# Reordering VectorE's batch step: reciprocal first, output wait behind the statistics

## The chip, the cores and the metric

The kernel runs on one core of a Trainium2 chip. TensorE (matmuls into PSUM), VectorE, ScalarE and GpSimd (element-wise work) and SyncE (here the engine that issues every DMA) each run their own instruction stream in order and meet through semaphores. The metric is the device time of one execution in microseconds; the profile comes from one execution of its own.

## The reference

A gated cross-attention block and a quantised feed-forward block over 64 batches of 256 tokens by 256 features, with 120 context keys per batch and 16 heads. Cut to what matters:

```python
x = x + tanh(g_xattn) * attention(layernorm(x), ctx, ctx)   # 16 heads of 16
x = x + tanh(g_ffn) * ffn_quantised(layernorm(x))           # 256 -> 1024 -> 256

P = softmax(q @ k.T * scale);  O = P @ v                    # per head
attention = concat(O) @ Wo + bo
# ffn: activations rounded to 8 bits with one scale from the maximum over everything,
# weights rounded to 8 bits per channel
```

## The kernel before

The kernel has two phases. The first, which holds all edited lines, does layer norm, attention, the residual, and the statistics of the second layer norm, batch by batch, and stores the sum to DRAM. The second reads it back and does the feed-forward block; its quantisation needs a maximum over all batches, so it begins when the first has ended.

The first phase is a software pipeline written out by hand. `batches` runs a function `step(i, r, turn)` on every engine, for `i` from -2 to 68, where `r` is `i` modulo 4; the middle steps are a hardware loop. In one step each engine works on several batches at once: on VectorE, statistics of batch `i + 2`, score maxima of batch `i`, the reciprocal of the softmax denominators of batch `i - 3`, and the residual of batch `i - 4`. `exists(i, n)` says whether batch `i + n` is there. Each engine's order within a step is the order of the lines; semaphores that count batches tie the engines together.

The path of one batch's attention output goes as follows. The value product on TensorE also sums the softmax weights (a column of ones beside the values), ScalarE copies both to `od` (`heads_kept`), and SyncE gathers the denominators into `den_c` (`denominators`, at the end of its step). In the next step VectorE inverts them (`reciprocal_sums`, after `den_landed`), SyncE saves the result to `r_dram` (`reciprocals_saved`), moves the odd heads (`odd_heads_moved`), spreads the keys of another batch (`keys_low_spread`, four DMAs) and, when the save has landed, reads the reciprocals back repeated over the rows (`reciprocals_spread`, two DMAs into `r_rows`). GpSimd multiplies (`normalised_output`, L472, tile `o_f`). ScalarE rounds `o_f` to the high half `o_hi` (`o_high`, L611), GpSimd subtracts to get the low half `o_lo` (`o_low`, L476), and at the end of its step TensorE multiplies both with `Wo` (`output`, 12 matmuls on lines 725 to 727 through the helper `split_product`) and raises `op_done`. In the next step VectorE adds that product from PSUM to `xres` (`residual`, L1045), which also takes row maxima into `x2_max`; `top_kept` (L1056) copies these, and `residual_statistics` (L1052) takes the mean and variance statistics, after which SyncE stores `xres`.

What sets the order around the change: TensorE's first scores of a step wait for `x2_done`, since they write the PSUM bank that the residual reads. GpSimd's `rstd` and first normalisation of batch `i + 2` wait for VectorE's `aggregate` and stand ahead of `normalised_output` in its queue. Odd and even steps differ. Keys and context are worked on in pairs of batches: `keys_low` (VectorE, L1011, tile `k_lo_n`) and the key product run in even steps, and in odd steps SyncE issues eight DMAs of `keys_high_spread`, ScalarE runs `context_high` at its end and GpSimd `context_low` (L465, tile `ctxT_lo`) between `o_f` and `o_lo`. The maxima (L1027, tile `m_neg`) are eight per step; `keys_low` and `queries_low` come behind the fourth and `inputs_low` (L992) behind the sixth. At step 64 VectorE also quantises a weight matrix.

Of the kernel before, what the change touches and what calls it, by code (L numbers as in the profile page):

```python
# [31 lines left out]
QT = SEQ // P  # L32
# [20 lines left out]
def build(nc, x, ctx_in, g_xattn, g_ffn, wq, bq, wk, bk, wv, bv, wo, bo, w1, b1, w2, b2, out):  # L53
# [8 lines left out]
    with keep:  # L62
# [165 lines left out]
        def halved(r, turn, n):  # L228

            return turn * 2 + (r + n) // 2  # L230
# [18 lines left out]
        def exists(b, n):  # L249

            return not isinstance(b, int) or 0 <= b + n < BATCH
# [716 lines left out]
        def _(dve):  # L968
# [11 lines left out]
            def statistics(b, r, turn, par):  # L980
                dve.wait_ge(x_loaded[r], 16 * turn + 16)
                for t in range(QT):
                    dve.bn_stats(ln1_bn[:, par, t], x_t[:, r, t]).then_inc(ln1_bn_t, 1)
# [55 lines left out]
            def reciprocal_sums(b, par, nth):  # L1039
                dve.wait_ge(den_landed[par], 16 * nth + 16)  # L1040
                dve.reciprocal(rden_c[:, par, :], den_c[:, par, :]).then_inc(rden_b, 1)  # L1041

            def residual(b, r):
                for t in range(QT):
                    last = dve.tensor_tensor_reduce(xres[:, r, t], bank[B_OP][:, t * D:(t + 1) * D], xres[:, r, t], 1.0, LOWEST,  # L1045
                                                    ALU.add, ALU.max, x2_max[:, r, t:t + 1])
                last.then_inc(x2_done, 1)
# [14 lines left out]

            def step(i, r, turn):
                par = r % 2
                if exists(i, -4):
                    dve.wait_ge(xres_ready, i - 3)
                    dve.wait_ge(op_done, i - 3)
                if exists(i, -3):
                    reciprocal_sums(i - 3, 1 - par, halved(r, turn, -3))
                if exists(i, -4):  # L1070
                    residual(i - 4, r)
                if exists(i, 2):
                    statistics(i + 2, slot(r, 2), turned(r, turn, 2), par)
                if exists(i, 2):
                    dve.wait_ge(ln1_bn_t, QT * i + 3 * QT)
                if exists(i, -4):
                    top_kept(i - 4, r)
                if exists(i, 2):
                    aggregate(i + 2, par)
                if exists(i, -4):  # L1080
                    residual_statistics(i - 4, r)
                if isinstance(i, int) and i == 1:
                    dve.wait_ge(tanhs, 2)
# [155 lines left out]
```

## Time and profile before

| | |
|---|---|
| three runs | 1658.43, 1658.78 (median) and 1663.2 us |
| the profiled execution | 1657.5 us, span 1655.7 us |
| busy share of the span | TensorE 79%, VectorE 65%, ScalarE 63%, GpSimd 39% |
| first phase, steady part (94.8 to 1123.5 us) | granted clock of TensorE 0.89; VectorE busy 623 of 1029 us |
| first phase, last steps (1139.7 to 1234.1 us) | granted clock 0.77; VectorE busy 39.5 of 94.4 us |
| second phase (1234.1 to 1655.7 us) | granted clock 0.96; VectorE busy 351 of 422 us |

No engine is busy throughout in the first phase, so the shares do not say what bounds it; the idle times and who ended them do. In the rows below, a line of the page names the code line, the engine, the operation and its tiles, then busy time and mean duration, then the idle time of the engine just before it and what ended most of that. A timeline row has the start, the duration, the engine and line, the operation, and in brackets the idle time before it and its releaser. SPq is SyncE's DMA queue, PE is TensorE, DVE VectorE, ACT ScalarE and POOL GpSimd.

### The profile page before, as it was taken

How to read it: one execution, taken by the hardware profiler on the slowest of the kernel's cores; microseconds unless marked ns; L12 is line 12 of the kernel's file. 1: busy time of each engine (PE TensorE's matmuls, PEld its weight loads, DVE VectorE, ACT ScalarE, POOL GpSimd, SP SyncE). 2: the span in 40 equal slices, each digit the busy share in tenths (PEclk: the TensorE clock that was granted, in tenths of full speed). 3: DMA queues.
4: the chain of work that ended last, by engine and by line, in shares of the span. 5: the costliest groups of instructions: out<-in, count | busy, mean ns of one | idle time of the engine just before them, and what ended most of it. 6: DMA issues, size and time to landing. Idle time of an engine off the chain costs nothing.

```text
span 1655.7 us, 31460 instructions
## 1 busy us (share of the span) xinstructions
PE 1305.4 (79%) x9594; PEld 992.8 (60%) x9640; DVE 1077.5 (65%) x2203; ACT 1047.9 (63%) x1742; POOL 653.1 (39%) x724
## 2 busy tenths in 40 slices
PE   4787877887778788787788787878735888899998
PEld 3666666666656666665566666667522444466665
DVE  3765565666555666665556566655525999788887
ACT  4665666666666666665666666665525666577776
POOL 5334333333343333333433333333218876133332
PEclk9998899889988988999889889998857999999999
DMA  3222223222322232223222322232113332144444
GB/s 96 77 76 78 71 78 92 71 75 79 85 77 70 77 93 70 75 81 84 77 70 78 92 70 75 82 90 84 56 54 113 115 102 88 41 138 152 152 152 153
DMA packets 155145, 146.60 MB, mean 89 GB/s; under 512 B 41952, under 2 KB 142560, under 8 KB 155104
## 3 DMA queue, kind: packets, MB, share of 16 engines
q1 hardware_dynamic: 155104, 146.08, 29.9%
q8 instruction: 22, 0.36, 0.1%
q14 instruction: 19, 0.16, 0.0%
HBM read 78.39 MB, written 34.60 MB: 68 GB/s over the span
## 4 chain that ended last, share of the span: by engine, by line
issue 33%; PE 24%; POOL 15%; DMA 9%; SPq 8%; DVE 8%; ACT 2%; POOLq 1%; DVEq 0%; ACTq 0%
PE psum L912 9%; DMA r_rows<-r_dram 6%; PE psum L941 6%; SPq L325 4%; POOL o_f L472 4%; DVE acc_max L1139 4%; PE psum L725 3%; POOL o_lo L476 3%; PE psum L727 2%; PE psum L726 2%; POOL xres L442 2%; DMA x_dram<-xres 2%; POOL xn L460 2%; DVE rden_c L1041 1%; POOL ln_rs L452 1%
## 5 line engine op out<-in xcount | busy, mean ns | idle before, releaser
L1027 DVE TENSOR_REDUCE m_neg<-psum 128x4 f32<-128x480 f32 x512 | 324.3, 654 | 100.7 <-PE psum L805 93.1
L598 ACT ACTIVATE probs<-psum 120x512 f32<-120x512 f32 x512 | 290.2, 592 | 22.1 <-PE psum L835 10.6
L834 PE MATMUL psum<-q_pair,kh_hi 128*120 128x256 f32 x1024 | 282.0, 297 | 3.2 <-DVE x_max L1045 1.3
L725 PE MATMUL psum<-w_hi,o_hi 128*128 128x256 f32 x256 | 97.0, 379 | 234.7 <-POOL o_lo L476 234.5
L912 PE MATMUL psum<-xqT,w1q 128*128 (+1 forms) x978 | 249.1, 383 | 26.6 <-DVE acc_max L1139 18.4
L835 PE MATMUL psum<-q_max,kh_lo 80*120 80x256 f32 x1024 | 269.5, 284 | 0.0
L472 POOL TENSOR_TENSOR o_f<-od,r_rows 128x512 f32<-128x512 f32 x64 | 81.2, 1269 | 389.6 <-DMA r_rows<-r_dram 282.6
L834 PEld LDWEIGHTS psum<-q_pair,kh_hi 128*120 128x120 f32 x1024 | 188.2, 184 | 61.2 <-ACT probs L598 42.0
L725 PEld LDWEIGHTS psum<-w_hi,o_hi 128*128 128x128 f32 x256 | 66.1, 258 | 249.3 <-issue 188.4
L713 ACT ACTIVATE h_i<-psum,hid_bias,hid_scale 128x512 int16<-128x512 f32 x256 | 178.4, 779 | 55.3 <-PE psum L912 45.4
L805 PE MATMUL psum<-kh_hi,q_pair 128*128 128x480 f32 x512 | 203.5, 398 | 12.4 <-DVE m_neg L1027 12.3
L617 ACT ACTIVATE q_max<-psum 16x1024 fp32r<-16x1024 f32 x64 | 64.9, 1013 | 227.3 <-PE psum L814 227.3
L835 PEld LDWEIGHTS psum<-q_max,kh_lo 80*120 80x120 f32 x1024 | 188.5, 184 | 8.3
L1041 DVE RECIPROCAL rden_c<-den_c 64x64 f32<-64x64 f32 x64 | 34.9, 545 | 218.5 <-PE psum L727 215.1
L912 PEld LDWEIGHTS psum<-xqT,w1q 128*128 128x128 bf16 x1024 | 92.2, 98 | 130.6 <-DVE acc_max L1139 29.1
L1139 DVE TENSOR_REDUCE acc_max<-psum 128x1024 f32 (+1 forms) x128 | 151.0, 1222 | 23.6 <-PE psum L912 18.4
L562 ACT ACTIVATE q_pair<-psum,bq_c 64x256 fp32r<-64x256 f32 x256 | 120.3, 470 | 51.9 <-PE psum L727 49.4
L849 PE MATMUL psum<-probs,v_one 120*32 120x256 f32 x2048 | 137.9, 387 | 0.0
L539 POOL TENSOR_TENSOR x_t<-x_t,out_bias 128x1024 f32<-128x1024 f32 x32 | 76.3, 2387 | 153.6 <-DMA x_t<-x_dram 146.7
L941 PE MATMUL psum<-w2q,h_q 128*128 128x256 bf16 x1024 | 127.2, 273 | 0.7 <-DVE h_q L1178 0.7
L1000 DVE SCALAR_TENSOR_TENSOR q_pair<-psum,bq_c,q_pair 64x256 fp32r<-64x256 f32 x256 | 123.7, 483 | 5.1 <-ACT q_pair L562 0.2
L941 PEld LDWEIGHTS psum<-w2q,h_q 128*128 128x128 bf16 x1024 | 100.0, 98 | 32.6 <-DVE h_q L1178 1.4
(149 smaller groups left out, 2876.3 us busy)
## 6 DMA issues: line engine op xcount, KB each, us to landing
x_t<-x_dram SPq DMA_DIRECT2D x64, 512.0 KB, 4.2
x_t<-in_x SPq DMA_DIRECT2D x64, 256.0 KB, 4.3
r_rows<-r_dram SPq DMA_DIRECT2D x128, 128.0 KB
x_dram<-xres SPq DMA_DIRECT2D x64, 256.0 KB, 5.0
out<-y_t SPq DMA_DIRECT2D x32, 512.0 KB, 3.2
kh_hi<-k_hi_n SPq DMA_DIRECT2D x256, 60.0 KB, 2.8
od<-od SPq DMA_DIRECT2D x64, 128.0 KB, 2.0
ctx_t<-in_ctx SPq DMA_DIRECT2D x32, 240.0 KB, 5.4
```

What stands on the lines that cost most here:

```text
L472: pool.tensor_tensor(o_f[:], od[:, par, 0], r_rows[:, par], ALU.mult).then_inc(norm_done, 1)
L598: act.activation(probs[0:KEYS, c, hl:hl + 2], bank[B_ST[p % 2]][0:KEYS].rearrange("k (e s) -> k e s", e=2), ACT.Exp, scale=SCALE).then_inc ...
L713: last = act.activation(h_i[:, k, i], bank[2 * (k % 2) + i], ACT.Relu, bias=hid_bias[:, f:f + 1], scale=hid_scale[:, f:f + 1])
L725: pe.matmul(dst, left[0], right[0], start=first, stop=False)
L805: pe.matmul(bank[B_S[u % 2]][:, 0:HH * KEYS].rearrange("p (j k) -> p j k", j=HH), q_pair[:, r, c, h, t * P:(t + 1) * P], kh_hi[:, r // 2, ...
L834: pe.matmul(dst, kh_hi[:, r // 2, h, j, r % 2, c], q_pair[:, r, c, h], start=True, stop=False)
L835: last = pe.matmul(dst, kh_lo[0:HALF + HEADS, par, h, j, c], q_max[0:HALF + HEADS, par, c, h], start=False, stop=True)
L849: last = pe.matmul(bank[B_O[c]][ROWS * j:ROWS * (j + 1), g * SEQ:(g + 1) * SEQ], v_one[0:KEYS, r, c * HC + 2 * j + g].rearrange("k d o -> ...
L912: last = pe.matmul(bank[banks + i], w1q[:, c, f * P:(f + 1) * P], xqT[:, c, bass.ds(g * GROUP, GROUP)], start=(c == 0), stop=(c == CH - 1))
L941: last = pe.matmul(bank[4 + t][:, 0:D], h_q[:, r, f, t * P:(t + 1) * P], w2q[:, f], start=(f == 0), stop=(f == FC - 1))
L1027: dve.tensor_reduce(m_neg[:, par, t, h:h + 4], bank[B_S[u % 2]][:, 0:HH * KEYS].rearrange("p (h k) -> p h k", h=HH), AX.X, ALU.max, negate ...
L1139: dve.tensor_reduce(acc_max[:, 2 * k:2 * k + 2, bass.ds(g, 1)], psum[:, b0:b0 + 2], AX.X, ALU.max).then_inc(f1_max_p, 1)
```

## The change

On VectorE only, in `step`. The reciprocal of batch `i - 3` moves to the head of the step, ahead of the waits for `xres_ready` and `op_done`. The statistics of batch `i + 2`, and the wait for their end, come next, ahead of the same two waits. Behind these come `top_kept`, now of batch `i - 5` instead of `i - 4` (the maxima that the step before left, whose slot in the ring of four is `slot(r, -1)`), `aggregate`, and then `residual` with `residual_statistics` right behind it. Everything below (weights, maxima and the rest) and every other engine is as it was.

```diff
             def step(i, r, turn):
                 par = r % 2
+                if exists(i, -3):
+                    reciprocal_sums(i - 3, 1 - par, halved(r, turn, -3))
+                if exists(i, 2):
+                    statistics(i + 2, slot(r, 2), turned(r, turn, 2), par)
+                    dve.wait_ge(ln1_bn_t, QT * i + 3 * QT)
                 if exists(i, -4):
                     dve.wait_ge(xres_ready, i - 3)
                     dve.wait_ge(op_done, i - 3)
-                if exists(i, -3):
-                    reciprocal_sums(i - 3, 1 - par, halved(r, turn, -3))
-                if exists(i, -4):
-                    residual(i - 4, r)
-                if exists(i, 2):
-                    statistics(i + 2, slot(r, 2), turned(r, turn, 2), par)
-                if exists(i, 2):
-                    dve.wait_ge(ln1_bn_t, QT * i + 3 * QT)
-                if exists(i, -4):
-                    top_kept(i - 4, r)
+                if exists(i, -5):
+                    top_kept(i - 5, slot(r, -1))
                 if exists(i, 2):
                     aggregate(i + 2, par)
                 if exists(i, -4):
+                    residual(i - 4, r)
                     residual_statistics(i - 4, r)
```

## Rows read from the trace of the kernel before

**Rows 1.** The page's costliest groups: the first matmul of the output product.

```profile
L725 PE MATMUL psum<-w_hi,o_hi 128*128 128x256 f32 x256 | 97.0, 379 | 234.7 <-POOL o_lo L476 234.5
```

**Rows 2.** Timeline of VectorE, one even step, one odd step, the next start.

```profile
618.51 0.84 DVE L1011 SCALAR_TENSOR_TENSOR k_lo_n<-psum,bk_c,k_hi_n 128x240 fp32r<-128x240 f32 x2 [1.71 <-ACT k_hi_n L576]
...
623.26 1.21 DVE L1027 TENSOR_REDUCE m_neg<-psum 128x4 f32<-128x480 f32 x2
624.95 0.55 DVE L1041 RECIPROCAL rden_c<-den_c 64x64 f32<-64x64 f32 x1 [0.47 <-PE psum L727]
...
626.05 0.74 DVE L983 BATCH_NORM_STATS2 ln_bn<-x_t 128x6 f32<-128x256 f32 x2
...
638.55 1.21 DVE L1027 TENSOR_REDUCE m_neg<-psum 128x4 f32<-128x480 f32 x2
645.50 0.54 DVE L1041 RECIPROCAL rden_c<-den_c 64x64 f32<-64x64 f32 x1 [5.74 <-PE psum L727]
```

**Rows 3.** Timeline of SyncE's DMA queue in the same odd step.

```profile
629.45 1.20 SPq L345 DMA_DIRECT2D r_rows<-r_dram  x2
...
637.34 0.61 SPq L331 DMA_DIRECT2D den_c<-od  x1
```

**Rows 4.** Timeline of GpSimd in the same odd step.

```profile
635.50 1.26 POOL L472 TENSOR_TENSOR o_f<-od,r_rows 128x512 f32<-128x512 f32 x1 [5.58 <-DMA r_rows<-r_dram]
639.94 1.20 POOL L465 TENSOR_TENSOR ctxT_lo<-ctx_t,ctxT_hi 128x480 fp32r<-128x480 f32 x1 [3.18 <-ACT ctxT_hi L556]
```

**Rows 5.** Timeline of ScalarE: that odd step, then an even step of the long kind.

```profile
636.80 0.63 ACT L611 ACTIVATE o_hi<-o_f 128x512 fp32r<-128x512 f32 x1 [2.56 <-POOL o_f L472]
...
694.99 0.63 ACT L611 ACTIVATE o_hi<-o_f 128x512 fp32r<-128x512 f32 x1 [1.66 <-POOL o_f L472]
```

**Rows 6.** Timeline of TensorE in that odd step: first scores, then the output product.

```profile
626.91 0.28 PE L834 MATMUL psum<-q_pair,kh_hi 128*120 128x256 f32 x1
...
642.49 0.58 PE L725 MATMUL psum<-w_hi,o_hi 128*128 128x256 f32 x1 [6.78 <-POOL o_lo L476]
```

**Rows 7.** Timeline of VectorE, other even steps: the first, a long one, the last.

```profile
103.78 0.84 DVE L1011 SCALAR_TENSOR_TENSOR k_lo_n<-psum,bk_c,k_hi_n 128x240 fp32r<-128x240 f32 x2 [1.53 <-ACT k_hi_n L576]
...
110.41 0.54 DVE L1041 RECIPROCAL rden_c<-den_c 64x64 f32<-64x64 f32 x1 [0.67 <-POOL xres L442]
...
699.01 0.55 DVE L1041 RECIPROCAL rden_c<-den_c 64x64 f32<-64x64 f32 x1 [1.05 <-PE psum L727]
...
1133.44 0.84 DVE L1011 SCALAR_TENSOR_TENSOR k_lo_n<-psum,bk_c,k_hi_n 128x240 fp32r<-128x240 f32 x2 [1.53 <-ACT k_hi_n L576]
...
1139.73 0.55 DVE L1041 RECIPROCAL rden_c<-den_c 64x64 f32<-64x64 f32 x1 [0.34 <-issue]
```

**Rows 8.** DMA issues by line: size, median us from issue to landing.

```profile
r_dram<-rden_c SPq DMA_DIRECT2D x64, 16.0 KB, 1.7
```

**Rows 9.** Timeline of TensorE: output products after two idle times.

```profile
1171.51 0.58 PE L725 MATMUL psum<-w_hi,o_hi 128*128 128x256 f32 x1 [3.49 <-POOL o_lo L476]
...
1188.73 0.39 PE L725 MATMUL psum<-w_hi,o_hi 128*128 128x256 f32 x1 [2.22 <-POOL o_lo L476]
```

**Rows 10.** GpSimd's additions of L442, all 64: duration ns min/median/max, first and last start.

```profile
L442 POOL TENSOR_TENSOR xres<-x_t,bo_b x64: 1267/1279/1655, 46.2 to 1188.6; 128x512 f32<-128x512 f32 x64
```

**Rows 11.** Timeline of VectorE beside the longest of them.

```profile
46.03 0.68 DVE L1086 TENSOR_TENSOR w_lo<-w_raw,w_hi 128x512 fp32r<-128x512 f32 x1
```

**Rows 12.** Timeline of VectorE: the last five reciprocals.

```profile
1156.84 0.54 DVE L1041 RECIPROCAL rden_c<-den_c 64x64 f32<-64x64 f32 x1 [2.08 <-issue]
...
1174.53 0.55 DVE L1041 RECIPROCAL rden_c<-den_c 64x64 f32<-64x64 f32 x1 [5.82 <-PE psum L727]
...
1190.52 0.54 DVE L1041 RECIPROCAL rden_c<-den_c 64x64 f32<-64x64 f32 x1 [3.31 <-PE psum L727]
...
1205.23 0.55 DVE L1041 RECIPROCAL rden_c<-den_c 64x64 f32<-64x64 f32 x1 [6.50 <-PE psum L727]
...
1219.82 0.54 DVE L1041 RECIPROCAL rden_c<-den_c 64x64 f32<-64x64 f32 x1 [12.56 <-PE psum L727]
```

## Prediction

> **What bounds the kernel now.** I read the page first, then the waits of the first phase, then the timeline of one pair of batch steps engine by engine, then the end of that phase. The first phase (64 batches in a software pipeline, to about 1234 us) is where every edited line lies; the 421 us behind it hold none of them and stay as they are.
>
> TensorE's costliest idle group is the first matmul of the output product, 234.7 us, nearly all behind `o_lo` on GpSimd [rows 1]. So TensorE stands and waits for the normalised output. That output hangs on a loop: VectorE inverts the denominators, SyncE sends them out through memory and spreads them (`r_rows`), GpSimd multiplies (`o_f`), ScalarE and GpSimd split it (`o_hi`, `o_lo`), TensorE multiplies, and before the change VectorE may invert the next batch only after that product. The steps come in two kinds, and the sum needs them apart.
>
> The odd step, 624.95 to 645.50 in the example: the reciprocal runs at 624.95 [rows 2], the two `r_rows` issues go out at 629.45 behind the key copies in the same queue [rows 3], `o_f` starts at 635.50 after 5.58 us of waiting for `r_rows` [rows 4], ScalarE had waited 2.56 us for it [rows 5], GpSimd does `ctxT_lo` and `o_lo`, and TensorE, idle for 6.78 us, starts the output at 642.49 [rows 6]. Every engine in it waits for the next link, so this step is the chain from its reciprocal: 20.55 us long. TensorE alone would have been ready 6.8 us sooner, ScalarE 2.6.
>
> The even step, which ends at 624.95: VectorE's tail decides. From `k_lo_n` at 618.51 it works almost without a gap to the end of the last maxima at 623.26 + 1.21 = 624.47, 5.96 us, and then waits 0.47 us for the output product before it may invert [rows 2]. In about half of the even steps the wait is 1.05 us, as at 699.01 [rows 7], because ScalarE had itself waited for `o_f` (1.66 us at 694.99 [rows 5]) and was late for everything behind it.
>
> **The change part by part.** The instructions stay the same, about a dozen per step; only their order on VectorE and the place of two waits change.
>
> The reciprocal ahead of the output wait. In the odd step it saves the wait at its head: the reciprocal can start when the maxima end. (The denominators are long there: they are sent at the end of the step before.) In the even step the reciprocal leaves its place at 645.50 and goes to where VectorE becomes free, 638.55 + 1.21 = 639.76, a wait of 5.74 us that goes [rows 2]. Its denominators are issued at 637.34 [rows 3]; with some 2 us to land (a 16 KB transfer of the same queue takes 1.7 [rows 8]) they arrive at about 639.4, so they may hold it a few tenths, which costs nothing, because the even step's chain is not what ends last: `o_f` would be ready 5 us before ScalarE asks for it. What this does buy is the ScalarE wait of the long kind of even step, up to 1.66 us [rows 5]. What is late next there is VectorE's own tail from `k_lo_n`.
>
> So the price of an even step is read from `k_lo_n` to the next reciprocal. Of 29 such stretches the first is 110.41 - 103.78 = 6.63, the last 1139.73 - 1133.44 = 6.29 [rows 7], the longest 7.85, the mean 6.77. After the change each should be the gapless 5.96 less the 0.1 by which an unheld instruction overlaps its predecessor, 5.87. That is 0.90 a pair, 29 x 0.90 = 26 us. Bounds: the last stretch with its 6.29 would give 0.42 (12 us); above, the longest with its 7.85 would give 1.98 (57 us). I take 26, the mean of all rows.
>
> The odd step itself keeps its 20.6: its links run in the same order. TensorE's idle stretch there shrinks from 6.78 to about 5.9; idles down to 3.49 us are followed by matmuls at the lower clock (the first lasts 0.58 us), and one of 2.22 is not (0.39) [rows 9], so it still starts the output at 1.2 GHz.
>
> The statistics ahead of the output wait, and the wait for them directly behind: 0.74 us [rows 2] that now lie in VectorE's idle stretch in the even step. The copy of the maxima, one batch late, and the aggregate come before the residual, the residual's statistics directly behind it with a wait for its end, 0.1 to 0.2 us. Nothing queued behind these on VectorE is the bound: the first maxima of either step wait for TensorE or start with it. What can be late is the residual, since TensorE's next first scores overwrite the bank it reads. In the odd step it ended at about 626.1, where the statistics start [rows 2]; now it starts 0.5 sooner but has 0.74 + 0.16 of statistics and some 0.3 of copy and aggregate in front of it: 626.8, against 626.91 when TensorE issues those scores [rows 6]. Cover of 0.1 us; where it is gone, a few tenths fall on a TensorE that idles 5.9 us later in that step, so nothing. The aggregate reaches GpSimd 1 us sooner; GpSimd then waits for `r_rows` anyway. On SyncE the saves, the spreads and the key copies of even steps leave 5 us sooner, and then it waits in the store for the residual's statistics, as early as it could go.
>
> The extra load on GpSimd. In odd steps `ctxT_lo` and `o_lo` (639.94 on, [rows 4]) had VectorE idle beside them; now the reciprocal and the statistics run there, and both GpSimd operations are links of the chain. The trace has one collision: the GpSimd addition of 1.28 us median took 1.66 once [rows 10], beside a VectorE subtraction of two SBUF tensors at 46.03 [rows 11]. So the cost is between 0 and 0.38 us an odd step by that row, and 1.28 if the reciprocal and statistics shut GpSimd out altogether; I take 0, as the statistics already run beside GpSimd's small operations without lengthening them. The Trainium skill, SBUF — State Buffer, section "Who interferes with whom", says that VectorE disturbs GpSimd when it has two SBUF inputs (or runs in a two-port mode) and does not with a single one; the row at 46.20 agrees with the first half, and the moved operations have a single SBUF input. By that rule the cost is 0; without the exemption the sum would be 11 us worse.
>
> The end of the phase. In its last steps little other work is left, and the loop itself is the time: reciprocals at 1156.84, 1174.53, 1190.52, 1205.23 and 1219.82, with VectorE idle 2.08, 5.82, 3.31, 6.50 and 12.56 before them [rows 12]. With the loop cut: the first goes at 1156.84 - 2.08 - 0.4 (carried in), so about 2.5 sooner; its output, no longer behind 3.49 us of idle TensorE but about 1.3, runs at 2.4 GHz (its 12 matmuls start 0.12 us apart instead of 0.21, 1.1 less) and ends 3.7 sooner. The second has 5.82 + 0.4 to gain: 6.3, and so has its output. The third follows its maxima, which TensorE's quicker start advances by 3.7 to 4.8, plus its own 3.31: 8.0, its output 9.1 with the clock. The fourth follows the quantised weights, 1205.23 - 6.50, which move with the second output (6.3): 12.8. The last follows the third output (9.1) by way of its denominators, sent after ScalarE's last copy: with 2 us to land it goes at about 1200, 19.6 sooner, and the rest of its loop stays. So the phase ends 20 us sooner here, 19.5 without the 0.4 counted already. Bounds: 12.6, if only the last wait goes, and 30.3, the sum of the five waits.
>
> Sum: the profiled execution took 1657.5 (span 1655.7 and 1.8 around it). 1657.5 - 26 - 19.5 = 1612. The median shown is 1.3 above that execution, so 1613.
>
> **The rivals.** (1) Only the end gains: the odd step's chain is not led by its reciprocal, but `r_rows` lands when something else in the queue lets it. For it: 4.85 us from the end of the second issue, 630.65, to `o_f`. Against: SyncE waited for nothing but the reciprocal. Time 1658.8 - 20 = 1639. (2) The collision on GpSimd: 29 odd steps at 0.38 give 11 us, 1624; at 1.28, 37 us, 1650. For it: the one long row [rows 10]; against: its partner [rows 11] had two SBUF inputs. (3) TensorE's clock stays up through the odd step's shorter idle time: the output's 12 matmuls save 1.1 us and the 12 query matmuls behind them as much, 29 x 2.2 = 64 us more, 1549. Against: the fall after 3.49 us of idling [rows 9]. (4) The other side: the late residual. The first scores of the odd step wait for it; each 0.1 us that it slides beyond 626.91 moves TensorE, ScalarE and VectorE in that step. ScalarE's slack before `o_f` is 2.56 - 0.9 = 1.7, so it costs time from a slide of 1.8 us, and outweighs the gain of 46 us from 1.8 + 46 / 29 = 3.4; at 4.5 it would be 1658.8 - 46 + 29 x 2.7 = 1691. Against: I find a slide of 0.7 in all. (5) It does not do what it says: the denominators land so late that they take the place of the output wait at both kinds of step. They would need 8 us to land, against 1.7 [rows 8]. Time 1658.
>
> **How the numbers follow.** Forecast 0.71, (1) 0.07, (2) 0.08, (3) 0.06, (4) 0.04, (5) 0.04. The forecast's own range goes about half way to each of its bounds (12 to 57 for the steps, 12.6 to 30.3 for the end, which need not fall together): 1592 to 1630. Reaching to (1), 1590 to 1642 leaves out (3), (4), (5) and the far end of (2). What a measurement can tell from no change is 0.3%, 5 us. Faster by more: 0.92; within: 0.04, case (5); slower: 0.04, case (4).
>
> **What would show it.** VectorE's waits for the output product ahead of the reciprocal vanish, and a wait of some 3 to 5 us turns up in even steps ahead of the copy or residual. The stretch from `k_lo_n` to the next reciprocal is 5.9 in every even step, ScalarE's wait for `o_f` is gone in even steps and 1.5 to 2 in odd ones, odd steps last 20.6, and TensorE's idle group before the output falls from 235 to about 190. The last five reciprocals follow the one before at 15, 14, 14, 10 and 8 us instead of 17, 18, 16, 15 and 15. A `ctxT_lo` or `o_lo` longer than 1.3 us would show (2); first scores waiting for `x2_done`, (4). Odd steps longer than 21 us would make the prediction wrong.

## The result and the profile after

The changed kernel took 1615.6 us (median of three, 1615.38 to 1622.37) against 1658.78: the ratio is 0.974, 95% interval 0.971 to 0.978. The forecast was 1613. The profile below is of the execution of 1622.37 us (span 1620.6), so its differences from the profile before add up to 35 us, not to the 43 of the medians.

Two distances place the time. From the third reciprocal to the 59th (28 pairs of steps) it was 1139.73 - 110.41 = 1029.32 us before [rows 7] and is 1119.34 - 111.67 = 1007.67 now: 36.76 us a pair against 35.99. From that reciprocal to the first row of the second phase it was 96.05 (its row stood at 1235.78) and is 1201.48 - 1119.34 = 82.14. So the steps gave 21.7 us and the end of the phase 13.9; the start lost 1.3. The second phase is as long as it was, within 1 us.

Timeline of VectorE in the changed kernel: the end of an even step, one odd step, the start of the next even step (start, duration, engine and line, operation, in brackets the idle time before it and its releaser):

```profile
610.77 0.84 DVE L1011 SCALAR_TENSOR_TENSOR k_lo_n<-psum,bk_c,k_hi_n 128x240 fp32r<-128x240 f32 x2 [1.71 <-ACT k_hi_n L576]
...
615.51 1.21 DVE L1027 TENSOR_REDUCE m_neg<-psum 128x4 f32<-128x480 f32 x2
616.64 0.53 DVE L1041 RECIPROCAL rden_c<-den_c 64x64 f32<-64x64 f32 x1
617.10 0.68 DVE L983 BATCH_NORM_STATS2 ln_bn<-x_t 128x6 f32<-128x256 f32 x2
618.10 0.17 DVE L1056 COPY ln_max<-x_max 128x2 f32 x1 [0.32 <-DVE ln_bn L983]
...
631.46 0.53 DVE L1041 RECIPROCAL rden_c<-den_c 64x64 f32<-64x64 f32 x1
...
637.38 0.17 DVE L1056 COPY ln_max<-x_max 128x2 f32 x1 [4.78 <-PE psum L727]
```

Neither reciprocal has a wait ahead of it, where [rows 2] had 0.47 and 5.74 us. The wait for the output product has not gone away in the even step: it stands behind the reciprocal and the statistics now, ahead of the copy (4.78 us), where the reciprocal is no longer queued behind it. From `k_lo_n` to the reciprocal it is 616.64 - 610.77 = 5.87, and so in each of the 29 even steps.

The odd step is still a chain of waits, one row from each engine's timeline in the same stretch: SyncE's queue, GpSimd, ScalarE, TensorE.

```profile
621.13 1.20 SPq L345 DMA_DIRECT2D r_rows<-r_dram  x2
```

```profile
627.27 1.27 POOL L472 TENSOR_TENSOR o_f<-od,r_rows 128x512 f32<-128x512 f32 x1 [6.17 <-DMA r_rows<-r_dram]
631.72 1.20 POOL L465 TENSOR_TENSOR ctxT_lo<-ctx_t,ctxT_hi 128x480 fp32r<-128x480 f32 x1 [3.18 <-ACT ctxT_hi L556]
632.88 1.26 POOL L476 TENSOR_TENSOR o_lo<-o_f,o_hi 128x512 fp32r<-128x512 f32 x1
```

```profile
612.79 0.63 ACT L611 ACTIVATE o_hi<-o_f 128x512 fp32r<-128x512 f32 x1
...
628.58 0.63 ACT L611 ACTIVATE o_hi<-o_f 128x512 fp32r<-128x512 f32 x1 [1.99 <-POOL o_f L472]
```

```profile
634.26 0.58 PE L725 MATMUL psum<-w_hi,o_hi 128*128 128x256 f32 x1 [6.22 <-POOL o_lo L476]
```

The reads go out 4.49 us after the reciprocal (4.50 before, by [rows 2, 3]); ScalarE still waits for `o_f` in the odd step, 1.99 where [rows 5] had 2.56, and no longer in the even one; TensorE still idles 6.22 us (6.78 in [rows 6]) and its first matmul still takes 0.58 us. The page's two groups of TensorE that the prediction looked at:

```profile
L834 PE MATMUL psum<-q_pair,kh_hi 128*120 128x256 f32 x1024 | 282.5, 297 | 2.4 <-ACT q_max L617 2.2
...
L725 PE MATMUL psum<-w_hi,o_hi 128*128 128x256 f32 x256 | 94.8, 370 | 202.8 <-POOL o_lo L476 202.7
```

The idle time before the output product fell from 234.7 [rows 1] to 202.8, and the first scores (L834) do not wait for `x_max`, so the residual is not late for them. The summaries of the two GpSimd lines in the chain (count, then minimum, median and maximum in ns, then first and last start):

```profile
L465 POOL TENSOR_TENSOR ctxT_lo<-ctx_t,ctxT_hi x32: 1195/1196/1217, 14.6 to 1099.0; 128x480 fp32r<-128x480 f32 x32
```

```profile
L476 POOL TENSOR_TENSOR o_lo<-o_f,o_hi x64: 1257/1264/1666, 92.7 to 1195.3; 128x512 fp32r<-128x512 f32 x64
```

`ctxT_lo`, which now runs beside the reciprocal and the statistics, keeps the 1.20 us of [rows 4]. `o_lo` begins after they have ended in all but 3 of its 64 cases and keeps its median too; one of the three took 1.67.

The end of the phase: VectorE's last reciprocals, and below them SyncE's queue around the last one.

```profile
1119.34 0.53 DVE L1041 RECIPROCAL rden_c<-den_c 64x64 f32<-64x64 f32 x1
1134.96 0.53 DVE L1041 RECIPROCAL rden_c<-den_c 64x64 f32<-64x64 f32 x1
1149.86 0.55 DVE L1041 RECIPROCAL rden_c<-den_c 64x64 f32<-64x64 f32 x1
1161.32 0.55 DVE L1041 RECIPROCAL rden_c<-den_c 64x64 f32<-64x64 f32 x1
1174.61 0.54 DVE L1041 RECIPROCAL rden_c<-den_c 64x64 f32<-64x64 f32 x1
1185.47 0.55 DVE L1041 RECIPROCAL rden_c<-den_c 64x64 f32<-64x64 f32 x1 [6.17 <-DMA den_c<-od]
...
1201.48 0.39 DVE L1109 TENSOR_TENSOR mean<-ln_bn 128x128 f32<-128x128 f32 x1
```

```profile
1175.17 0.51 SPq L336 DMA_DIRECT2D r_dram<-rden_c  x1
...
1178.81 1.14 SPq L345 DMA_DIRECT2D r_rows<-r_dram  x2
1179.99 0.45 SPq L289 DMA_DIRECT2D x_dram<-xres  x1
1180.56 0.57 SPq L331 DMA_DIRECT2D den_c<-od  x1
```

Four of the five waits of [rows 12] are gone. The last is 6.17 us and now for the denominators: issued at 1180.56, used at 1185.47.

### The profile page after: what moved, and what is told of

Same layout as the page of the kernel before. It is cut to its first block, busy times and chain, and to the rows that moved or that the text cites. A ratio compares the mean times of both kernels' runs of the same rounds, so it can differ in the third digit from the quotient of the medians.

```text
span 1620.6 us, 31479 instructions
## 1 busy us (share of the span) xinstructions
PE 1307.3 (81%) x9640; PEld 994.3 (61%) x9640; DVE 1080.7 (67%) x2203; ACT 1051.4 (65%) x1742; POOL 654.3 (40%) x724
## 4 chain that ended last, share of the span: by engine, by line
issue 35%; PE 23%; POOL 12%; DVE 10%; DMA 8%; SPq 8%; ACT 2%; POOLq 1%; DVEq 0%; ACTq 0%
PE psum L912 9%; DMA r_rows<-r_dram 7%; PE psum L941 6%; DVE acc_max L1137 4%; POOL o_f L472 4%; SPq L325 4%; DVE m_neg L1027 2%; POOL xres L442 2%; PE psum L725 2%; PE psum L726 1%; PE psum L727 1%; POOL xn L460 1%; SPq L340 1%; SPq L345 1%; POOL ln_rs L452 1%
## 5 line engine op out<-in xcount | busy, mean ns | idle before, releaser
L834 PE MATMUL psum<-q_pair,kh_hi 128*120 128x256 f32 x1024 | 282.5, 297 | 2.4 <-ACT q_max L617 2.2
L912 PE MATMUL psum<-xqT,w1q 128*128 (+1 forms) x1024 | 255.1, 383 | 22.3 <-DVE acc_max L1137 17.0
L725 PE MATMUL psum<-w_hi,o_hi 128*128 128x256 f32 x256 | 94.8, 370 | 202.8 <-POOL o_lo L476 202.7
L834 PEld LDWEIGHTS psum<-q_pair,kh_hi 128*120 128x120 f32 x1024 | 188.2, 184 | 60.4 <-ACT probs L598 41.2
L476 POOL TENSOR_TENSOR o_lo<-o_f,o_hi 128x512 fp32r<-128x512 f32 x64 | 81.6, 1275 | 186.4 <-ACT o_hi L611 186.4
```

The source lines that it names most:

```text
L725: pe.matmul(dst, left[0], right[0], start=first, stop=False)
L834: pe.matmul(dst, kh_hi[:, r // 2, h, j, r % 2, c], q_pair[:, r, c, h], start=True, stop=False)
L912: last = pe.matmul(bank[banks + i], w1q[:, c, f * P:(f + 1) * P], xqT[:, c, bass.ds(g * GROUP, GROUP)], start=(c == 0), stop=(c == CH - 1))
```

## The experiments

Each kernel's pair (28 pairs between the same two reciprocals) and end of phase (from the later one to the second phase's first row) come from its own profile, as above.

| kernel | median us | ratio and 95% interval | pair us | end us |
|---|---|---|---|---|
| before | 1658.78 | | 36.76 | 96.05 |
| changed | 1615.6 | 0.974 (0.971 to 0.978) | 35.99 | 82.14 |
| e1_recip_only | 1618.62 | 0.977 (0.975 to 0.978) | 35.84 | 80.96 |
| e2_all_but_recip | 1674.94 | 1.009 (1.007 to 1.010) | 37.38 | 95.41 |
| e3_recip_odd | 1628.72 | 0.981 (0.979 to 0.982) | 36.16 | 85.42 |
| e4_recip_even | 1660.77 | 1.001 (1.000 to 1.003) | 37.16 | 86.52 |
| e5_even_clean | 1640.5 | 0.988 (0.985 to 0.990) | 36.48 | 87.53 |
| e6_spread_first | 1560.65 | 0.940 (0.938 to 0.943) | 34.14 | 73.34 |
| e7_olow_first | 1506.38 | 0.906 (0.903 to 0.909) | 32.09 | 82.62 |
| e8_both | 1465.41 | 0.883 (0.879 to 0.887) | 30.87 | 72.26 |
| e9_both_old_order | 1444.74 | 0.872 (0.869 to 0.875) | 29.71 | 83.91 |
| e10_recip_behind | 1461.28 | 0.881 (0.878 to 0.884) | 30.22 | 85.77 |
| e11_last_den | 1618.39 | 0.975 (0.972 to 0.977) | 36.05 | 78.67 |
| e12_residual_early | 1438.19 | 0.865 (0.863 to 0.867) | 29.95 | 73.92 |

### Which part of the change does it

**e1: the reciprocal alone.** The statistics stay behind the output wait:

```diff
                 if exists(i, -3):
                     reciprocal_sums(i - 3, 1 - par, halved(r, turn, -3))
-                if exists(i, 2):
-                    statistics(i + 2, slot(r, 2), turned(r, turn, 2), par)
-                    dve.wait_ge(ln1_bn_t, QT * i + 3 * QT)
                 if exists(i, -4):
                     dve.wait_ge(xres_ready, i - 3)
                     dve.wait_ge(op_done, i - 3)
+                if exists(i, 2):
+                    statistics(i + 2, slot(r, 2), turned(r, turn, 2), par)
+                    dve.wait_ge(ln1_bn_t, QT * i + 3 * QT)
```

> The reciprocal alone goes ahead of the output wait; the statistics stay behind it, the rest as in the changed kernel. Theory (the gain is the reciprocal's): as the changed kernel, 1615 +- 5 us; from k_lo_n to the next reciprocal 5.87 us in every even step; in even steps the statistics now stand 0.9 us behind the output wait, and first scores still do not wait for the residual (it ends about 2.1 us after the product, they start 3.3 after it). Rival (the statistics' place carries part of the gain, since the aggregate and the residual come sooner): 1625 to 1635.

Measured 0.977 against 0.974, with intervals that overlap. The reciprocal's place carries the whole gain; the statistics ahead of the wait add nothing that can be measured. (e1 keeps the late copy and the aggregate ahead of the residual; e2 has these without the reciprocal.)

**e2: everything but the reciprocal.** It stays directly behind the output wait, and so behind the statistics:

```diff
-                if exists(i, -3):
-                    reciprocal_sums(i - 3, 1 - par, halved(r, turn, -3))
                 if exists(i, 2):
                     statistics(i + 2, slot(r, 2), turned(r, turn, 2), par)
                     dve.wait_ge(ln1_bn_t, QT * i + 3 * QT)
                 if exists(i, -4):
                     dve.wait_ge(xres_ready, i - 3)
                     dve.wait_ge(op_done, i - 3)
+                if exists(i, -3):
+                    reciprocal_sums(i - 3, 1 - par, halved(r, turn, -3))
```

> Everything of the change but the reciprocal, which stays directly behind the output wait, and so behind the statistics too. Theory: no gain; in odd steps of the short kind, where the wait was 0.46 us, the statistics (0.74 + 0.16) now hold the reciprocal 0.45 us longer, in those with a 1.05 us wait they are hidden: 1659 to 1672. Rival (the new order of statistics, aggregate and residual is worth something by itself): 1640 to 1652.

Measured 1674.94, 0.9% slower than before and 3 us above the upper end of what was expected. VectorE at the end of an even step of this kernel:

```profile
554.27 0.84 DVE L1011 SCALAR_TENSOR_TENSOR k_lo_n<-psum,bk_c,k_hi_n 128x240 fp32r<-128x240 f32 x2 [1.71 <-ACT k_hi_n L576]
...
560.14 0.74 DVE L983 BATCH_NORM_STATS2 ln_bn<-x_t 128x6 f32<-128x256 f32 x2
561.19 0.55 DVE L1041 RECIPROCAL rden_c<-den_c 64x64 f32<-64x64 f32 x1 [0.30 <-DVE ln_bn L983]
```

From `k_lo_n` to the reciprocal it is 6.92 us here (6.65 to 6.92 in 27 of the 29 even steps, 7.5 and 7.7 in the other two), against 5.87 in the changed kernel: the statistics lie in the chain as soon as the reciprocal stands behind them. So they cost nothing in the change only because the reciprocal passed them. Against the kernel before, which waits for the output product in this stretch, it grew by only 0.10 us (6.87 on average, 6.77 before), of the 0.62 by which the pair is longer. Another 0.38 lies between the even step's reciprocal and `k_lo_n`, where TensorE's query product runs longer at the lower clock (granted clock over the 28 pairs 0.87, 0.89 before); why it does is open.

**e3 and e5: the reciprocal first at one kind of step alone.** In the first (e3) it is first where the index of the step is odd, in the second (e5) where it is even. In e3 the even step's reciprocal stands behind the statistics and the output wait; in e5 the odd step's does, first behind that wait, with the statistics after it.

```diff
-                if exists(i, -3):
+                if exists(i, -3) and r % 2 == 1:
                     reciprocal_sums(i - 3, 1 - par, halved(r, turn, -3))
 ...
                     dve.wait_ge(op_done, i - 3)
+                if exists(i, -3) and r % 2 == 0:
+                    reciprocal_sums(i - 3, 1 - par, halved(r, turn, -3))
```

> The reciprocal ahead of the output wait in odd steps only; in even steps it stays behind it. Theory: the wait at the head of odd steps goes (mean 0.68 us, 20 us in 29 pairs), ScalarE's wait for o_f in even steps stays, so that k_lo_n to the next reciprocal is 5.9 in short ones and up to 7 in long ones; at the end of the phase about 9 us: 1625 to 1635. Rival (the 5.7 us wait of even steps is what counts): 1645 or more.

```diff
-                if exists(i, -3):
+                if r % 2 == 0 and exists(i, -3):
                     reciprocal_sums(i - 3, 1 - par, halved(r, turn, -3))
-                if exists(i, 2):
+                if r % 2 == 0 and exists(i, 2):
                     statistics(i + 2, slot(r, 2), turned(r, turn, 2), par)
 ...
                     dve.wait_ge(op_done, i - 3)
+                if r % 2 == 1 and exists(i, -3):
+                    reciprocal_sums(i - 3, 1 - par, halved(r, turn, -3))
+                if r % 2 == 1 and exists(i, 2):
+                    statistics(i + 2, slot(r, 2), turned(r, turn, 2), par)
+                    dve.wait_ge(ln1_bn_t, QT * i + 3 * QT)
```

> As the run before it with the reciprocal ahead in even steps only, but in odd steps the reciprocal is the first thing behind the output wait, ahead of the statistics. Theory (in that run the statistics ahead of the odd reciprocal took back what the even one gave): k_lo_n to the next reciprocal 6.4 instead of 6.8, odd steps 20.9 instead of 21.35; 10 us in 28 pairs and 9 at the end of the phase, 1640 +- 8 us. Rival (the even reciprocal is worth nothing): 1655 or more.

Both came as the theory said: 1628.72 and 1640.5. A pair gains 0.60 us from the odd step's reciprocal and 0.28 from the even step's, together 0.88, where the changed kernel gained 0.77 and e1 0.92. The end of the phase gains 10.6 and 8.5, together more than the 13.9 that both give at once. In e5 the wait ahead of the odd reciprocal is there, as it was before the change, and short (waits in 94 to 900 us: engine, line, waited for, us in total, times, longest):

```profile
DVE rden_c L1041 <- PE psum L727: 9.3, 20, 0.5
```

**e4: the even step alone, with the statistics ahead of the odd step's reciprocal.** In odd steps the reciprocal was left behind the output wait and behind the statistics as well.

```diff
-                if exists(i, -3):
+                if exists(i, -3) and r % 2 == 0:
                     reciprocal_sums(i - 3, 1 - par, halved(r, turn, -3))
 ...
                     dve.wait_ge(op_done, i - 3)
+                if exists(i, -3) and r % 2 == 1:
+                    reciprocal_sums(i - 3, 1 - par, halved(r, turn, -3))
```

> The reciprocal ahead of the output wait in even steps only; in odd steps it stays behind it. Theory: the 5.7 us wait of even steps goes, but buys only ScalarE's wait for o_f: k_lo_n to the next reciprocal 6.4 in all even steps (10 us in 29 pairs), and 13 us at the end of the phase: 1632 to 1642. Rival (the 5.7 us wait was on the path): 1620 or less. If odd steps had a bound of their own, this run would be as fast as the whole change.

Missed: 1660.77, no gain. VectorE at the end of an even step:

```profile
624.09 0.84 DVE L1011 SCALAR_TENSOR_TENSOR k_lo_n<-psum,bk_c,k_hi_n 128x240 fp32r<-128x240 f32 x2 [1.71 <-ACT k_hi_n L576]
...
629.97 0.74 DVE L983 BATCH_NORM_STATS2 ln_bn<-x_t 128x6 f32<-128x256 f32 x2
631.01 0.55 DVE L1041 RECIPROCAL rden_c<-den_c 64x64 f32<-64x64 f32 x1 [0.30 <-DVE ln_bn L983]
```

From `k_lo_n` to the reciprocal it is 6.92 us: the hold of e2 again. e5 is the clean form of this question; the two differ by 20 us, for what stands ahead of the reciprocal in the odd step (the granted clock is lower as well, 0.87 against 0.89 in e5).

### What the rest of the odd step's chain is worth

**e6: SyncE sends the reciprocals' spread ahead of the key copies.** All else is as in the changed kernel.

```diff
-                if exists(i, 0):
-                    keys_low_spread(i, halved(r, turn, 0), r // 2, par, par)
                 if exists(i, -3):
                     reciprocals_spread(i - 3, other, halved(r, turn, -3))
+                if exists(i, 0):
+                    keys_low_spread(i, halved(r, turn, 0), r // 2, par, par)
```

> The changed kernel, and SyncE issues the two r_rows reads ahead of the four key copies. Theory (the odd step is the chain from its reciprocal by way of r_rows): the reads go out 2.3 us after the reciprocal instead of 4.5, so odd steps are 2.0 us shorter, which is all of ScalarE's remaining wait for o_f: 28 x 2.0 = 56, 1560 +- 15 us. Rival (something else in the queue decides when r_rows lands): o_f no sooner, 1610 or more.

Measured 1560.65, as the theory said, though with some luck: the steps gave 52 us instead of 56, and the end of the phase another 9 that the theory had not counted. The same waits as above, in e6:

```profile
DVE rden_c L1041 <- DMA den_c<-od: 55.0, 23, 3.5
...
ACT o_hi L611 <- POOL o_f L472: 0.7, 1, 0.7
```

ScalarE's wait for `o_f`, 45.7 us in that stretch of the changed kernel, is gone. So the place of `r_rows` in SyncE's queue held the odd step for longer than the reciprocal's place on VectorE did: a pair loses another 1.85 us. It does not make the reciprocal's place worthless (that is rival 1): the two are links of one chain, and each gives its own length. The new wait for the denominators, 2.4 us in every even step, is the first sign of what binds in e8.

**e7: GpSimd computes `o_lo` ahead of `ctxT_lo`.**

```diff
-                if r % 2 == 1 and exists(i, 3):
-                    context_low(halved(r, turn, 3), ((r + 3) // 2) % 2)
                 if exists(i, -3):
                     o_low(i - 3)
+                if r % 2 == 1 and exists(i, 3):
+                    context_low(halved(r, turn, 3), ((r + 3) // 2) % 2)
```

> The changed kernel, and in odd steps GpSimd does o_lo ahead of ctxT_lo, which waits for the last thing that ScalarE does in the step. Theory: o_lo ends 3.3 us after o_f starts instead of 6.9, so odd steps are 3.6 us shorter, 28 x 3.6 = 100, 1515 us; if TensorE's idle time, then 2.3 us, leaves its clock up, 2.2 more a pair, 1455. Rival (another engine is next within 1 us): 1590.

Measured 1506.38, 9 us below the first figure; the second, with the clock up, came about only in part. Of the 28 output products of odd steps 16 still begin at the lower clock (the first matmul takes 0.54 to 0.58 us) and 12 at the higher (0.38 to 0.43), after idle times of much the same length, 2.4 to 3.3 us. One of the 16:

```profile
633.94 0.58 PE L725 MATMUL psum<-w_hi,o_hi 128*128 128x256 f32 x1 [2.64 <-POOL o_lo L476]
```

TensorE idles 2.64 us here instead of 6.22. `o_lo` had stood behind `ctxT_lo`, which waits for a conversion that ScalarE does last in its step: 3.9 us a pair. That includes what the clock gave, 0.94 on average from 300 to 900 us against 0.88 in the changed kernel.

**e8: both.**

> Both of these orders together. Theory: the odd chain is 5.6 us shorter and TensorE idles under 1 us ahead of the output, so that its clock stays up: 28 x (5.6 + 2.2) = 218, 1400 us; with the clock as it was, 1460. Rival (the two hide each other, a third engine binds): no faster than the better of the two alone.

Measured 1465.41, 65 us above the figure with the clock up. The clock did go up, 0.99 on average from 300 to 900 us, though it still fell in 8 of the 28 pairs: these take 32.17 us on average, the other 20 take 30.35. But the odd step's shorter time came with something new at the head of the even step (waits of e8 in 94 to 900 us, and VectorE there):

```profile
DVE rden_c L1041 <- DMA den_c<-od: 62.5, 26, 3.4
PE psum L834 <- DVE x_max L1045: 49.4, 26, 2.7
```

```profile
708.99 0.55 DVE L1041 RECIPROCAL rden_c<-den_c 64x64 f32<-64x64 f32 x1 [2.31 <-DMA den_c<-od]
...
710.78 0.39 DVE L1045 CUSTOM_DVE_ANT_0 xres<-psum,xres 128x256 f32<-128x256 f32 x1
```

With a short chain the reciprocal comes before its denominators have landed. It is first in VectorE's order, so its wait holds the residual too, and with it TensorE's first scores. That is the late residual of rival 4, brought about by the landing of rival 5: both were of no weight in the changed kernel, and both are there once the chain is short.

### Is the change still worth its place on a short chain?

**e9: e8 with VectorE's order of before.** VectorE's lines are those of the kernel before, in full; SyncE and GpSimd are as in e8.

> VectorE's order of the kernel before, with the spread ahead of the key copies on SyncE and o_lo ahead of ctxT_lo on GpSimd (e8 has the same two, with the changed order of VectorE, and took 1465). If the change is worth as much on a short chain as on the long one, 1465 + 43 = 1508. My theory says not: in e8 the reciprocal of even steps waits 2.3 us for its denominators, longer than the output takes, so the output wait ahead of it costs nothing there; in odd steps ScalarE no longer waits for o_f, so a hold of some 0.4 us ahead of that reciprocal is hidden; and the residual, which in e8 stands behind reciprocal, statistics, copy and aggregate (1.3 us later than directly behind the reciprocal), comes sooner here, and with it the first scores that wait for it: 27 to 29 pairs at up to 1.3 us sooner, 14 us lost at the end of the phase: 1440 to 1470.

Measured 1444.74: with the two other edits in place, the order before the change is 20 us faster than the changed one. Its pairs are 1.16 us shorter and its end of phase is 11.7 us longer. Of the 1.16, 0.64 remains where the clock stays up in both (29.71 against 30.35; the residual comes directly behind the reciprocal, with no statistics, copy and aggregate between). The rest goes with the clock, which falls in none of e9's pairs. The same waits in e9, the second of which is what the change removes:

```profile
DVE rden_c L1041 <- DMA den_c<-od: 81.7, 27, 4.2
...
DVE rden_c L1041 <- PE psum L727: 11.8, 25, 0.5
```

**e10: e8, in even steps with the reciprocal behind the residual.**

```diff
-                if exists(i, -3):
+                if r % 2 == 1 and exists(i, -3):
                     reciprocal_sums(i - 3, 1 - par, halved(r, turn, -3))
 ...
                     residual_statistics(i - 4, r)
+                if r % 2 == 0 and exists(i, -3):
+                    reciprocal_sums(i - 3, 1 - par, halved(r, turn, -3))
```

> e8 with one edit: in even steps alone the reciprocal stands behind the residual and its statistics. Theory: in e8 the even reciprocal waits 2.3 us for its denominators and holds the residual, whose end TensorE's first scores await (idle 1.77 us, 22 times in the steady part); GpSimd still waits 2.5 us for r_rows of that step but its product is asked for 3 us later, so the reciprocal may come later. Scores start 1.4 to 1.8 us sooner, 29 pairs: 1410 to 1430. Rival: the first scores then wait for ScalarE's q_pair, which ends at about the same time (711.1 against 711.66), or the even step's o_f becomes late: gain under 0.5 us a pair, 1450 to 1465.

Missed: 1461.28, in the range of the rival. The steps did gain, 0.65 us a pair, 18 us in all, less than half of what was expected. Most of that goes with the clock, which falls in one pair instead of eight: where it stays up a pair takes 30.22 us, against 30.35 in e8. The first scores wait less for the residual (25.8 us instead of 49.4), but `o_f` is late for ScalarE again (28.4 us, 0.4 in e8):

```profile
ACT o_hi L611 <- POOL o_f L472: 28.4, 28, 2.4
PE psum L834 <- DVE x_max L1045: 25.8, 24, 1.6
```

And the end of the phase lost 13.5 us, which was not thought of: there the even step's reciprocal stood behind the output product again.

**e12: e8 with the residual ahead of the statistics.** The reciprocal stays first; behind the output wait come the copy, the residual, the statistics, the residual's statistics and the aggregate.

```diff
-                if exists(i, 2):
-                    statistics(i + 2, slot(r, 2), turned(r, turn, 2), par)
-                    dve.wait_ge(ln1_bn_t, QT * i + 3 * QT)
 ...
                     top_kept(i - 5, slot(r, -1))
-                if exists(i, 2):
-                    aggregate(i + 2, par)
                 if exists(i, -4):
                     residual(i - 4, r)
+                if exists(i, 2):
+                    statistics(i + 2, slot(r, 2), turned(r, turn, 2), par)
+                    dve.wait_ge(ln1_bn_t, QT * i + 3 * QT)
+                if exists(i, -4):
                     residual_statistics(i - 4, r)
+                if exists(i, 2):
+                    aggregate(i + 2, par)
```

> e8 (1465) with the reciprocal still first in every step, but behind the output wait the order is copy of the maxima, residual, statistics, residual's statistics, aggregate, where e8 has the statistics ahead of the wait and the residual after copy and aggregate. Theory: what made e8 slower than e9 (1445) in the steps is only that the statistics, the copy and the aggregate stand ahead of the residual when the late denominators have held VectorE; and what e9 lost against e8 is only the end of the phase (84 us against 72). Both at once: steps as in e9 (1.18 us a pair shorter than e8, 33 us), end as in e8: 1425 to 1438. Rival: e9's shorter pairs came from its output wait ahead of the reciprocal, or the later statistics and aggregate now hold GpSimd's normalisation: 1445 or above.

Measured 1438.19, at the upper end of what was expected and the shortest time here, 13.5% below before. The end of the phase is nearly e8's (73.92), the pair 0.24 us longer than e9's. Half of the 0.24 is two pairs in which the clock fell (31.47 us; the other 26 take 29.84, e9's 29.71); the other half was not settled. So on the short chain it costs 0.92 us a pair, 26 us, to have the statistics and the aggregate ahead of the residual (e12 against e8). Where the clock stays up it costs 0.51; the rest goes with the clock, and that the order makes it fall was not shown. With the reciprocal ahead of the output wait the end of the phase is still 10 us shorter, of which 6.5 are left in the time (e12 against e9, which differ in the places of the copy and the aggregate too).

### The last denominators

**e11: the changed kernel, with one DMA moved in one step.**

```diff
+                last = isinstance(i, int) and i == BATCH + 1
+                if last:
+                    denominators(i - 2, par)
                 if exists(i, -3):
                     reciprocals_spread(i - 3, other, halved(r, turn, -3))
 ...
-                if exists(i, -2):
+                if not last and exists(i, -2):
                     denominators(i - 2, par)
```

> The changed kernel with one DMA moved, once: in step 65 SyncE sends the denominators of the last batch ahead of the two r_rows reads of batch 62, not behind them and the store. In the changed kernel they were issued at 1180.56 and their reciprocal ran at 1185.47. Theory (the transfer itself is short and lay in line behind 512 KB of other transfers): it is issued 1.3 us sooner, right behind ScalarE's last copy, and lands in 2 to 2.5 us; the last reciprocal comes 3 to 4 us sooner, and the phase ends 2 to 4 us sooner: 1612 to 1614 against 1615.6. Rival (this transfer takes 4 to 5 us there whatever is ahead of it): 1.3 us sooner at most, 1614.3 or above, with issue to reciprocal still over 4 us.

SyncE's queue in e11, and VectorE's last reciprocal (the helper lines have moved by three):

```profile
1177.64 0.57 SPq L331 DMA_DIRECT2D den_c<-od  x1
1178.26 1.14 SPq L345 DMA_DIRECT2D r_rows<-r_dram  x2
1179.44 0.45 SPq L289 DMA_DIRECT2D x_dram<-xres  x1
1180.13 0.51 SPq L336 DMA_DIRECT2D r_dram<-rden_c  x1
...
1184.73 1.49 SPq L345 DMA_DIRECT2D r_rows<-r_dram  x2
```

```profile
1179.56 0.55 DVE L1044 RECIPROCAL rden_c<-den_c 64x64 f32<-64x64 f32 x1 [1.92 <-DMA den_c<-od]
```

From issue to reciprocal it is 1.92 us instead of 4.91: the transfer was short and had lain behind those issued ahead of it. The time did not follow as expected (1618.39, a ratio equal to the changed kernel's): the end of phase is 3.5 us shorter in the profile. Of the 6.3 us by which the last reciprocal comes sooner (counted from the 59th), 2.8 are given back by the next link, whose save of 16 KB now lies behind the same reads and store: from 1180.13 to 1184.73, 4.6 us, before SyncE can send the reads that wait for it. A store alone does not do this: in e1 one was issued at 1177.29, the last denominators right behind it at 1177.78, and they were used at 1179.70, 1.92 us later. The Trainium skill, DMA: Bandwidth & Descriptors, section "Queues, rings and completion order", says that each DMA engine takes its descriptors in the order of the ring, and that the increment of a semaphore lands only after every earlier write of that engine. These rows agree with it: 1.92 us without the two reads just ahead, and 4.9 and 4.6 with them.

## Why the prediction came out as it did

**The bound and the reciprocal's place: right.** The stretch from `k_lo_n` to the reciprocal was to become 5.87 us in every even step and is 5.87 in all 29. ScalarE's waits for `o_f` in even steps are gone, the output wait turned up ahead of the copy with 4.78 us (3 to 5 were forecast), and odd steps nearly keep their length: from the reciprocal to the end of the output product they take 20.58 us on average, 20.47 before. e1 shows that this edit alone makes the gain, and e2 that without it there is a loss.

**The size of the steps' term: 26 us forecast, 21.7 in the profile shown, 25.7 in e1's** (36.76 - 35.84, 28 times). The price of 0.90 us a pair held in e1; in the execution profiled here it was 0.77. Two odd steps make up most of the difference: they took 21.6 and 21.9 us, the others 20.5, which over 28 pairs is 0.09 of the 0.13. In both SyncE was slow at one issue, the move of the odd heads, and the reads behind it left 5.4 and 5.9 us after the reciprocal instead of 4.5:

```profile
184.38 1.42 SPq L340 DMA_DIRECT2D od<-od  x1
185.93 2.56 SPq L325 DMA_DIRECT2D kh_lo<-k_lo_n  x4
188.53 1.19 SPq L345 DMA_DIRECT2D r_rows<-r_dram  x2
```

Why that issue took 1.42 us (1.89 in the other step, 1.36 once at the end of the phase, 0.51 to 0.60 in the other 61) is open.

**The end of the phase: 19.5 us forecast, 13.9 measured, 15.1 in e1.** This is the term that was mis-sized. The reciprocals were to follow one another at 15, 14, 14, 10 and 8 us and follow at 15.6, 14.9, 11.5, 13.3 and 10.9, so that the fourth comes 2.3 us later than forecast and the last 5.1. Two steps failed.

The first is "The second has 5.82 + 0.4 to gain: 6.3, and so has its output" (the sum is 6.2). Counted from the 59th reciprocal, the second comes 4.28 us sooner than before, and VectorE's wait for its output ends 47.54 us behind the 59th, where it ended 50.79 behind it before [rows 7, 12], which is 3.25 sooner:

```profile
1166.88 0.17 DVE L1056 COPY ln_max<-x_max 128x2 f32<-128x2 f32 x1 [5.01 <-PE psum L727]
```

Part of that is the clock: this output product, which in [rows 9] began after 2.22 us of idling with 0.39, begins after 3.32 now, at 1163.86, with 0.58, and takes 1.2 us longer in all. Another part is SyncE's slow issue at the start of this stretch (1.36 us at 1120.47), behind which the reads left 5.2 us after the reciprocal. The quantised weights, which follow that output and lead the fourth reciprocal, come 3.65 us sooner instead of 6.3.

The second is "with 2 us to land" for the last denominators: 2 us is what such a transfer takes without the reads ahead of it (1.92 in e11 and in e1), but here it stood behind two reads and a store, and took 4.91. The price of a transfer was taken from the median of another line [rows 8], without asking what is issued ahead of it. This step alone does not account for the term: in e1 the transfer took 1.92, and the end of the phase fell 4.4 us short all the same.

TensorE's idle time before the output fell to 202.8 and not to 190: an odd step's is 6.2 instead of the forecast 5.9 (28 times 0.3 is 8 of the 13); the rest was not taken apart.

**The statistics and the residual at nothing: right here, and only here.** After the change the first scores wait for `x_max` nowhere. The cover of 0.1 us held while the reciprocal had hardly a wait of its own (0.8 us in two steps). e8 has one of 2.4 us, the residual slides with it, and e12 prices the place of the statistics and the aggregate at 0.92 us a pair, 0.51 where the clock stays up.

**The collision on GpSimd at nothing: right in the steps** (`ctxT_lo` at its median beside the moved operations, which `o_lo` hardly meets), so rival 2 falls. **Rival 3**, the clock, stayed out at 6.22 us of idling, came in 12 of 28 odd steps at the 2.4 to 3.3 us of e7, and in every one at e8's 0.7 us (18 us in 26 waits). **Rival 1** falls by e3, e5 and e1; the queue it pointed at is worth more than the whole change all the same (e6). **Rivals 4 and 5** fall for the change and are what limits e8.

That the total came within 3 us of the forecast owes something to chance: the two terms fell short by 10 us in the profile shown, whose execution was 6.8 us above the median, and 4.7 us short in e1's.

## What to carry to other kernels

Where a few engines pass one batch around in a loop, an instruction that only waits for data long there should not stand behind a wait for the loop's own end; what the move is worth is read from the links that come late with it, and not from the length of the wait: here the wait of 0.5 to 1 us gave 0.60 us a pair, and the one of 5.7 us gave 0.28. An order is good for one balance of the loop: after two other links were shortened the same edit turned from 43 us gained to 20 us lost. There the reciprocal has a wait of its own in either order, and what the edit put between it and the residual is paid for; e12, which leaves the reciprocal first and takes the statistics and the aggregate out from between, is faster than both orders. So each time that a link goes, look again at who stands first in which queue, and price a transfer with what is issued ahead of it.

## What was not expected of the hardware

A VectorE operation with one tensor input can lengthen GpSimd's. The `o_lo` of 1.67 us ran from 1174.16, when VectorE was in this conversion of a weight matrix and had ended the operation with two inputs ahead of it, of the kind in [rows 11]:

```profile
1171.14 2.29 DVE L1036 TENSOR_TENSOR w_raw<-w_raw,r_w 128x2048 f32<-128x2048 f32 x1
1173.47 1.23 DVE L978 TENSOR_SCALAR w_int<-w_raw 128x2048 bf16<-128x2048 f32 x1
```

The TENSOR_TENSOR ended at 1173.43, before `o_lo` began. The TENSOR_SCALAR covers as many elements in 1.23 us instead of 2.29, so it runs at nearly twice the rate; in e11 `o_lo` took 1.77 beside the same line. In seven such overlaps, in seven runs, the GpSimd operation grew by the time that the two ran side by side less 0.13 to 0.17 us. Where GpSimd's `o_f` had begun first (e6, e8 and e12) the TENSOR_SCALAR itself took 2.18 to 2.19 us. The reciprocal and the statistics did nothing of the kind: the longest `ctxT_lo` beside them took 1.22. The Trainium skill, SBUF — State Buffer, section "Who interferes with whom", says that VectorE also shuts GpSimd out when it runs in a two-port mode; these rows agree as far as the rate tells the mode, and the second half of that rule, which had no row before the change, has one here.
